# Rows and late sums in the score banks, basis chunks ended a tile earlier, and the third head's products spread over the fourth head

**Profiler page.** How to read it: one execution, slowest core, us unless ns; L and a number is a source line. 1 busy time by engine, 2 the same in 40 slices (tenths; PEclk the granted TensorE clock), 3 DMA queues, 4 the chain that set the end, 5 groups by cost and what they waited for, 6 DMA issues and landing times.

```text
span 3030.6 us, 31334 instructions
## 1 busy us (share of the span) xinstructions
PE 2803.8 (93%) x11232; PEld 1790.0 (59%) x11232; DVE 2060.0 (68%) x3776; ACT 919.7 (30%) x1316; POOL 610.0 (20%) x491
## 2 busy tenths in 40 slices
PE   2999989999799998979998979999899999999999
PEld 0456566665456676546666545667545566456555
DVE  8999877776747786757776765777787876523211
ACT  4668632224212223212222221222322213113221
POOL 0000043340303343023334021334311000000000
PEclk9899999999899999989999989999999999999999
DMA  4000110002200001300000310000235244420001
GB/s 108 1 1 1 41 57 1 28 14 91 73 14 1 28 1 46 111 21 15 1 29 14 115 49 14 1 28 1 90 117 150 70 144 130 125 82 33 14 1 33
DMA packets 74966, 143.63 MB, mean 47 GB/s; under 512 B 11685, under 2 KB 12108, under 8 KB 74813
## 3 DMA queue, kind: packets, MB, share of 16 engines
q1 hardware_dynamic: 69276, 129.61, 14.1%
q0 software_dynamic: 5536, 12.03, 1.2%
HBM read 130.68 MB, written 10.92 MB: 47 GB/s over the span
## 4 chain that ended last, share of the span: by engine, by line
PE 72%; DVE 17%; issue 5%; ACT 4%; DVEq 2%; DMA 1%; POOL 0%; POOLq 0%; ACTq 0%
PE ps L1707 14%; PE ps L1936 11%; PE ps L1965 10%; PE ps L1801 5%; DVE prob L1107 5%; PE ps L1910 5%; PE ps L1609 5%; PE ps L1679 4%; DVE x L1089 3%; PE ps L1627 2%; PE ps L1957 2%; DVE ps L1042 2%; PE ps L1790 2%; PE ps L1775 2%; ACT prob L1477 2%
## 5 line engine op out<-in xcount | busy, mean ns | idle before, releaser
L1707 PE MATMUL ps<-yT,w 128*128 128x416 f32 (+1 forms) x1152 | 430.1, 528 | 64.0 <-DVE qk_lo L1033 51.2
L730 POOL TENSOR_TENSOR pacc<-pacc,prob 125x628 f32<-125x628 f32 (+1 forms) x288 | 405.2, 1407 | 367.5 <-DVE prob L1126 367.5
L1477 ACT ACTIVATE prob<-prob 125x628 f32<-125x628 f32 x320 | 232.9, 728 | 581.6 <-DVE prob L1107 581.6
L1801 PE MATMUL ps<-prob,big 125*128 125x314 f32 x1280 | 392.9, 429 | 13.7 <-DVE prob L1126 12.6
L1707 PEld LDWEIGHTS ps<-yT,w 128*128 128x128 f32 x1152 | 221.4, 195 | 242.8 <-issue 220.5
L1965 PE MATMUL ps<-pieces,counts_r 125*125 125x512 f32 x1400 | 354.8, 408 | 0.0
L1126 DVE SCALAR_TENSOR_TENSOR prob<-prob,typed 125x628 f32<-125x628 f32 x320 | 260.1, 813 | 70.2 <-ACT prob L1477 68.0
L1965 PEld LDWEIGHTS ps<-pieces,counts_r 125*125 125x125 f32 x1400 | 258.4, 186 | 77.3 <-issue 17.4
L1790 PE MATMUL ps<-qk_hi 128*125 128x314 f32 x640 | 270.5, 423 | 14.9 <-DVE prob L1107 14.5
L1801 PEld LDWEIGHTS ps<-prob,big 125*128 125x128 f32 x1280 | 227.9, 190 | 78.1 <-DVE prob L1126 23.8
L1107 DVE TENSOR_TENSOR prob<-ps,shift 125x628 f32<-125x628 f32 x320 | 257.3, 804 | 21.2 <-PE ps L1792 17.7
(11 more groups left out here) (228 smaller groups left out, 4253.9 us busy)
## 6 DMA issues: line engine op xcount, KB each, us to landing
basis<-in_basis SPq DMA_DIRECT2D x160, 256.0 KB, 2.7
lite_ring<-in_basis SPq DMA_DIRECT2D x120, 256.0 KB, 2.7
w<-in_m_w SPq DMA_DIRECT2D x8, 1024.0 KB, 6.6
w<-in_wk SPq DMA_DIRECT2D x5, 1024.0 KB, 5.5
w<-in_wv SPq DMA_DIRECT2D x4, 1024.0 KB, 5.4
oT<-in_cw SPq DMA_DIRECT2D x8, 512.0 KB, 4.4
w<-in_wq SPq DMA_DIRECT2D x4, 1024.0 KB, 5.4
w<-in_wo SPq DMA_DIRECT2D x4, 1024.0 KB, 5.5
```

The lines of the kernel that those rows point to most:

```text
L730: nc.gpsimd.tensor_tensor(pacc[:, c0:c0 + nn], pacc[:, c0:c0 + nn], prob[:, n % 3, p0:p0 + nn], ALU.add).then_inc(psum_done, 1)
L1477: A.activation(prob[:, n % 3, :], prob[:, n % 3, :], ACT.Exp, scale=DH ** -0.5).then_inc(exp_done, 1)
L1707: last = mm(lin_ps(job, 128, nn), weight[:, k, m * 128:(m + 1) * 128], lhs[:, k, c0:c0 + nn], start=(k == 0), stop=(k == KD - 1))
L1801: last = mm(o_halves[:, b, :], vrow[:, t, h * DH:(h + 1) * DH], prob[:, n % 3, b * QUARTER:(b + 1) * QUARTER], start=(t == 0), stop=(t == ...
```

**Old kernel.**

- time, median of 3 runs: 3034.12 us (3032.72 to 3034.18)
- time of the profiled execution: 3032.52 us
- its span: 3030.6 us
- TensorE matmuls (PE): 2803.8 us, 93%
- VectorE (DVE): 2060.0 us, 68%
- ScalarE (ACT): 919.7 us, 30%
- GpSimd (POOL): 610.0 us, 20%
- chain that ended last: PE 72%, DVE 17%, issue 5%, ACT 4%, DVE queue 2%
- granted TensorE clock, mean: 0.976 of full speed

**Task.**

```python
for i in range(NUM_BLOCKS):                      # 4
    y = _cond_layer_norm(x, cond, s1_w[i], s1_b[i], b1_w[i], b1_b[i])
    q = (y @ wq + bq).reshape(N, H, Dh) * Dh ** (-0.5)      # N = 1250, H = 4, Dh = 128
    k = (y @ wk + bk).reshape(N, H, Dh)
    v = (y @ wv + bv).reshape(N, H, Dh)
    scores = jnp.einsum('ehd,ehd->eh', q[src], k[dst])
    smax = jax.ops.segment_max(scores, src, num_segments=N)
    ex = jnp.exp(scores - smax[src])
    denom = jax.ops.segment_sum(ex, src, num_segments=N)
    attn = ex / denom[src]
    out = jax.ops.segment_sum(attn[:, :, None] * v[dst], src, num_segments=N)
    x = x + (out.reshape(N, D) @ wo + bo)
    y = _cond_layer_norm(x, cond, s2_w[i], s2_b[i], b2_w[i], b2_b[i])
    x = x + (relu(y @ m_w1[i] + m_b1[i]) @ m_w2[i] + m_b2[i])
...
w = jnp.einsum('rb,bio->rio', att, basis)        # third layer, 30 bases
```

**Modification.** For heads 0 to 2 the rows of the maxima are written to banks 0 to 2 of the scores, and the later half of the sums of all heads to bank 3, with semaphores of their own (`row_full`, `row_copied`, `late_sums`); the fourth head's rows stay in the shared slots. Output products of the third head stand at steps 0, 2, 4, 6, 8, 9, 11, 13, 15, 17 of the fourth head in place of 0 to 9. ScalarE copies the first half of the head's outputs once product 5 of the head before is done, and the second half once all are. The twelve late basis chunks of blocks 0 to 2 stand beside tiles 0 to 8 in place of 0 to 9. The low part of the network's bias is made after the attention's output in place of the block's start.

```diff
+OUT_AT = {h: range(T) for h in range(HEADS)}
+OUT_AT[HEADS - 1] = (0, 2, 4, 6, 8, 9, 11, 13, 15, 17)
...
+        def row_ps(h, n, g, parts, cols, c0=0):
+            if h == HEADS - 1:
+                return lin_ps(g["mrow"][h][n], parts, cols, c0)
+            return ps[0:parts, 512 * n + c0:512 * n + c0 + cols]
+        def den_ps(h, half, g, cols, c0):
+            if half == 0:
+                return lin_ps(g["den"][h], P, cols, c0)
+            return ps[0:P, 3 * 512 + c0:3 * 512 + c0 + cols]
...
 # VectorE, norm_tiles
                     if t < T - 1 and beside is not None:
                         beside(t)
-                if beside is not None:
-                    beside(T - 1)
...
 # VectorE, start of a block
-                dve.wait_ge(bias_hi, i + 1)
-                V.tensor_tensor(bias_r[32:64, :], brow[32:64, 2, :], bias_r[32:64, :].bitcast(F32),
-                                ALU.subtract).then_inc(bias_made, 1)
...
 # VectorE, steps
-                    for job in g["mrow"][h][-2:]:
-                        dve.wait_ge(lin_empty[job.slot], job.emptied)
+                    if h == HEADS - 1:
+                        for job in g["mrow"][h][-2:]:
+                            dve.wait_ge(lin_empty[job.slot], job.emptied)
+                    else:
+                        dve.wait_ge(row_copied, at(i, 3 * HEADS - 3, 3 * h + 3))
...
-                        if h and 1 <= j <= T:
-                            add_out(h - 1, j - 1)
+                        if h and j - 1 in OUT_AT[h]:
+                            add_out(h - 1, OUT_AT[h].index(j - 1))
...
                 norm_tiles(2 * i + 1, lambda t: add_out(HEADS - 1, t))
+                dve.wait_ge(bias_hi, i + 1)
+                V.tensor_tensor(bias_r[32:64, :], brow[32:64, 2, :], bias_r[32:64, :].bitcast(F32),
+                                ALU.subtract).then_inc(bias_made, 1)
...
                 def mix_at(t):
                     late = BASES - EARLY
-                    mix_lite(EARLY + late * t // T, EARLY + late * (t + 1) // T)
+                    n = T - 1 if i + 1 < BLOCKS else T
+                    mix_lite(EARLY + late * t // n, EARLY + late * (t + 1) // n)
...
 # ScalarE, copy_o
                     if h and half == 0:
+                        act.wait_ge(lin_full, g["out"][h - 1][T // 2].full)
+                    if h and half:
                         act.wait_ge(lin_full, g["out"][h - 1][-1].full)
...
 # TensorE, max_row
+                    if h and h < HEADS - 1:
+                        pe.wait_ge(shifted, at(i, EXPS, h * 2 * T))
-                    for n, job in enumerate(g["mrow"][h]):
-                        reuse(job)
+                    for n in range(3):
+                        if h == HEADS - 1:
+                            reuse(g["mrow"][h][n])
...
 # TensorE, denominators
-                    job = g["den"][h][half]
-                    reuse(job)
+                    if half == 0:
+                        reuse(g["den"][h])
+                    else:
+                        pe.wait_ge(shifted, at(i, EXPS, (h + 1) * 2 * T))
+                        if h + 1 < HEADS:
+                            pe.wait_ge(max_done, at(i, MAXES, (h + 2) * 2 * T))
...
 # TensorE, steps
+                        if j == 0 and h < HEADS - 1:
+                            pe.wait_ge(row_copied, at(i, 3 * HEADS - 3, 3 * h + 3))
+                        if j == 1 and h == HEADS - 1:
+                            pe.wait_ge(sums_read, at(i, HEADS, h))
                         exp_scores(h, j)
                         if h + 1 < HEADS:
+                            if j == 0 and h:
+                                pe.wait_ge(sums_read, at(i, HEADS, h))
...
-                        if h and j < T:
+                        if h and j in OUT_AT[h]:
...
-                            attended(h - 1, j)
+                            attended(h - 1, OUT_AT[h].index(j))
```

More of the change, by code:

```diff
@@ L84, in max_row @@
     def max_row(h):
-        if h < HEADS:
+        if h == HEADS - 1:
             g["mrow"][h] = [w.take() for _ in range(3)]
@@ L98, in plan_block @@
         if h:
-            g["out"][h - 1] = [w.take() for _ in range(T)]
+            g["out"][h - 1] = [w.take() for j in OUT_AT[h] if j <= DEN_AT]
         early = w.take()
+        if h:
+            g["out"][h - 1] += [w.take() for j in OUT_AT[h] if j > DEN_AT]
         project(h + 2, 0)
         project(h + 2, 4)
-        g["den"][h] = (early, w.take())
+        g["den"][h] = early
         project(h + 2, 5)
@@ L260, in build @@
         lin_full = sem("lin_full")
+        row_full = sem("row_full")
+        row_copied = sem("row_copied")
+        late_sums = sem("late_sums")
         lin_empty = [sem(f"lin_empty{s}") for s in range(2)]
@@ L1092, in reciprocals @@
                 def reciprocals(h, half):
-                    job, t0, t1 = g["den"][h][half], DEN_TILES[half][0], DEN_TILES[half][-1] + 1
-                    dve.wait_ge(lin_full, job.full)
-                    V.tensor_scalar(rden[:, t0:t1], lin_ps(job, P, t1 - t0, t0), 1.0e-30, None, ALU.max).then_inc(lin_empty[job.slot], 1)
+                    job, t0, t1 = g["den"][h], DEN_TILES[half][0], DEN_TILES[half][-1] + 1
+                    if half == 0:
+                        dve.wait_ge(lin_full, job.full)
+                    else:
+                        dve.wait_ge(late_sums, at(i, HEADS, h + 1))
+                    read = V.tensor_scalar(rden[:, t0:t1], den_ps(h, half, g, t1 - t0, t0), 1.0e-30, None, ALU.max)
+                    if half == 0:
+                        read.then_inc(lin_empty[job.slot], 1)
                     V.drain()
@@ L1439, in max_row @@
                             act.wait_ge(crow_out[b], 16 * len(range(b, T, TURNED)))
-                    for n, job in enumerate(g["mrow"][h]):
+                    for n in range(3):
                         t0, t1 = 4 * n, min(4 * n + 4, T)
[L1442 to L1445, removed]
+                        if h == HEADS - 1:
+                            act.wait_ge(lin_full, g["mrow"][h][n].full)
+                        else:
+                            act.wait_ge(row_full, at(i, 3 * HEADS - 3, 3 * h + n + 1))
+                        copy = A.activation(shift[:, t0 * P:t1 * P].rearrange("o (t n) -> o t n", n=P),
+                                     row_ps(h, n, g, P, (t1 - t0) * (P + 1)).rearrange("o (t n) -> o t n", n=P + 1)[:, :, 0:P],
+                                     ACT.Copy)
+                        if h == HEADS - 1:
+                            copy.then_inc(lin_empty[g["mrow"][h][n].slot], 1)
+                        else:
+                            copy.then_inc(row_copied, 1)
                 def copy_o(h, half):
@@ L1807, in max_row @@
                     pe.wait_ge(max_ready, at(i, HEADS, h + 1))
-                    for n, job in enumerate(g["mrow"][h]):
-                        reuse(job)
+                    if h and h < HEADS - 1:
+                        pe.wait_ge(shifted, at(i, EXPS, h * 2 * T))
+                    for n in range(3):
+                        if h == HEADS - 1:
+                            reuse(g["mrow"][h][n])
                         tiles = range(4 * n, min(4 * n + 4, T))
                         for t in tiles:
-                            last = mm(lin_ps(job, P, P + 1, (t - 4 * n) * (P + 1)), mxr[:, t:t + 1].to_broadcast([P, P]), minus_ident[:],
+                            last = mm(row_ps(h, n, g, P, P + 1, (t - 4 * n) * (P + 1)), mxr[:, t:t + 1].to_broadcast([P, P]), minus_ident[:],
                                       start=True, stop=True)
-                        last.then_inc(lin_full, 1)
+                        last.then_inc(lin_full if h == HEADS - 1 else row_full, 1)
                 if i == 0:
@@ L1846, in denominators @@
                 def denominators(h, half):
-                    job = g["den"][h][half]
-                    reuse(job)
+                    if half == 0:
+                        reuse(g["den"][h])
+                    else:
+                        pe.wait_ge(shifted, at(i, EXPS, (h + 1) * 2 * T))
+                        if h + 1 < HEADS:
+                            pe.wait_ge(max_done, at(i, MAXES, (h + 2) * 2 * T))
                     pe.wait_ge(psum_done, at(i, EXPS, h * 2 * T + (half + 1) * T))
                     for t in DEN_TILES[half]:
-                        last = mm(lin_ps(job, P, 1, t), pacc[:, t * P:(t + 1) * P], ones_f[0:P, 0:1], start=True, stop=True)
-                    last.then_inc(lin_full, 1)
+                        last = mm(den_ps(h, half, g, 1, t), pacc[:, t * P:(t + 1) * P], ones_f[0:P, 0:1], start=True, stop=True)
+                    last.then_inc(lin_full if half == 0 else late_sums, 1)
                 def attended(h, t):
```

**Predicted.** The prediction took TensorE to bound most of each of the four blocks, so its idle stretches count. From 3034 us it took 46 (hand-overs), 15 (rows and late sums) and 1 (bias): 2972 us, range 2960 to 2992.

**Outcome.** Run time went down by 2.5%.

The changed kernel takes 2959.22 us (median of 4 runs, 2956.19 to 2960.9) against 3033.85 us before (4 runs): a ratio of 0.9754, 95% interval 0.9737 to 0.977. One later execution of the kernel before took 3322.29 us at a lower granted clock (0.841) and is left out of every median here.

What follows compares the result with a forecast made beforehand.

Steps and rivals of the forecast that it cites:

- The pauses of 16.0 us at the hand-overs: TensorE's pause where one block hands over to the next, 16.02 us, shrinks to about 2 us with chunks ended earlier.
- low parts (one PSUM, one SBUF operand) aren't blocked by the addition: Low parts right after the last tile run unblocked beside GpSimd's 11.06 us addition, as the 0.80 us score shift does.
- the strongest way to a slower kernel: Low parts stand still behind GpSimd's addition, and new waits and late additions cost over 15 us: 3055 us; slower, chance 0.03.
- A faster clock after the pause: The first matmuls after each hand-over pause, which ran cold, speed up by an estimated 1.5 us.
- the term as a whole: At three block hand-overs, the shorter pause and faster first matmuls save 15.5 us each, 46 us.
- The rows of the maxima and the late sums taken out of the two shared slots: Placed in the scores' banks, they remove waits for low parts (11.0 us) and shift copies (5.0 us); taken as 15 us.
- The bias subtraction moved away from the block's start: Moving the bias subtraction out of the start of the block saves 1 us.
- the third head's products spread over the fourth: Brings about nothing: VectorE's shift, exponential, mask chain paces that head, and each addition to x costs the same anywhere.
- The second double chunk in the norm: The extra double chunk inside the norm costs at most 0.4 us per block.

**Why the prediction was right in its main cause and 13 us short.**

The cause of most of the gain is that VectorE's last basis chunk operations no longer run against GpSimd. Before, three times a launch, where one block hands over to the next, the last four of them (two SBUF operands each) met GpSimd's work, whose 11 us addition to x reads SBUF; each of the four was held until about half a us after a GpSimd operation had ended, and they spread over 18.7 us instead of 2.9. So the first low part of the next block, with which VectorE completes a projection, came after them, and TensorE paused 16.0 us. Moving the chunks one tile earlier, alone, took the kernel from 3032.4 to 2986.56 us, 45.8 of the 74.6 us. Leaving them in place and letting GpSimd wait for them gave 2985.17 us, so it is the contention and not their place.

Point by point:

- The pauses of 16.0 us at the hand-overs, forecast to shrink to about 2 us: right, 1.96 us each. Their cause was said in part: the prediction had one operation standing still behind the 11 us addition. That makes about 10.7 of the 15.8 us; the three before it were held about 5.1 us by GpSimd's operations on the norm's matrices.
- The forecast that low parts (one PSUM, one SBUF operand) aren't blocked by the addition, from a score shift of 0.80 us beside GpSimd: right, a low part inside the 11 us took 0.65 us. This was also the strongest way to a slower kernel, and it didn't come; the 3055 us given for it were not worked out term by term.
- A faster clock after the pause, 1.5 us each time, 4.5 in all: 4.0 us in the changed kernel, where the 32 matmuls after the pause took 13.12, 13.00 and 11.43 us for 14.25, 13.06 and 14.21, and 5.5 us with the chunks alone moved (11.43, 13.12, 11.43). The size is near, but it hangs on chance. In the kernel before, a stretch right after a pause of 16.0 us had a granted clock of 0.52 (five matmuls in 3.5 us). After the 1.96 us that remain the matmuls were still slowed at 11 of the 18 hand-overs of six kernels (13.0 to 13.1 us for 32) and ran at full speed at the other 7 (11.43 us). So it is partly luck that the term as a whole, forecast at 46 us, measured 45.8.
- The rows of the maxima and the late sums taken out of the two shared slots, forecast at 15 us: this is the step that failed, by its size. Putting them back alone took the changed kernel from 2959.22 to 2988.86 us, 29.6 us; doing them alone on the kernel before gave 25.5 us (at least 20.9 by its interval). The mechanism was the one forecast: two slots handed back and forth, with 11.0 us of waits of the rows for low parts and 5.0 us of the projections for copies. But the listed waits were already more than the 15 us taken: 20 us with the smaller ones of this chain (11.0 + 5.0, 1.3 of rows for copies, and 3.1 of projections for low parts, 51.2 less the 48.1 of the three long pauses). New waits took back only 1.8 of them (1.3 us at a head's first maxima, 0.5 of rows for copies), as the copies' new place lay under two projections. And a wait cost more than its idle time. At eleven places a launch (the eight boundaries to the second and third heads of the four blocks, and three block starts) TensorE makes the rows, then two projections, then the first scores. From the first row product to the first score it took 8.56 us and then 6.68, 1.88 us less for 1.46 us of listed waits, and at two of the eleven the projections ran 7.55 us for 5.85 at a lower granted clock. In the traces the 29.6 us are 22.9 at the eight boundaries between heads, 6.2 at the three hand-overs and 2.6 before the first head, less 3.2 lost at the boundaries to the fourth head; the last 1.1 or so lie elsewhere. Some of it is the clock's chance: with the rows in the slots the projections ran slow at two of the eight boundaries and before the first head, about 1.7 us each time, and at none of these places in the changed kernel.
- The bias subtraction moved away from the block's start, forecast at 1 us, and the third head's products spread over the fourth, forecast at nothing: together nothing, 2988.86 us with both (rows and late sums in the slots) against 2986.56 us with the chunks alone. The products put back to the first ten steps gave 2961.1 us for 2959.22: an addition to x takes VectorE the same time wherever it stands (steps of 2.99 us with one, 2.33 us without).
- The second double chunk in the norm, forecast at 0.4 us at most for a block: it doesn't show. The network's second products still start 5.24 us apart.
- Not foreseen: the boundaries between the third and the fourth head became 0.5 to 1.0 us longer, 3.0 us in all. With the late sums back in the slots three of the four are 7.9 us again. TensorE's products there ran at half the clock (0.50 granted for 1.9 us, 1.00 before). Why the clock falls there with the sums in bank 3 is open; no run took it apart.

**What to carry to other kernels.**

A busy engine can be standing still, as VectorE was here for 47 us a launch: compare a line's maximum with its median before believing its mean, and look at what GpSimd does in that stretch when VectorE's operation has two SBUF operands. Here moving VectorE's operations (45.8 us) and making GpSimd wait for them (47.2 us) gave the same. And when a chain of short waits between engines is taken away, count all of its waits at full value before discounting any: here some 20 us of listed waits, less 1.8 of new ones, were worth 26 to 30. Look too whether a wait that seems new stood at the same place before, put down to something else.

**What the runs showed of the hardware.**

- One VectorE operation on two SBUF operands that normally takes 0.75 us took 11.44 us beside GpSimd's 11.06 us addition, and is shown as busy, not idle. It and the three operations before it (1.82, 2.84 and 2.63 us) each ended 0.54 to 0.55 us after a GpSimd operation had. A bias subtraction of 0.68 us took 3.51 us, to half a us after the end of such an addition. Operations on one PSUM and one SBUF operand kept their 0.65 and 0.80 us.
- TensorE's granted clock after one and the same pause isn't the same each time: after 1.96 us it was 0.51 in one hand-over and 1.00 in another of one launch. These two lines are of the kernel with the chunks alone moved, the first matmuls after the pause:

```profile
1284.10:1287.40 3.30, 3.28 (x5) 1.81 (x6) 0.43 (x1) 0.00 (x0) 3.00 (x2) 0.51 0.00 0
813.60:816.90 3.30, 3.23 (x10) 1.82 (x11) 0.48 (x1) 0.16 (x1) 2.99 (x2) 1.00 0.00 0
```

So a term of 1.7 us for it (13.1 less 11.4 us for the 32 matmuls) can only be given as a chance; it was slow at 11 of 18 hand-overs.

- After two short waits, 1.00 and 0.46 us, sixteen matmuls took 7.55 us at 8 of 44 places and 5.85 us at the others; where the two waits were gone, they took 5.80 us at all 44.
